# A routed expert layer: the routing weights are spread over the partitions by DMA instead of by a matrix product, and the shared expert's tiles come first

### Which function is being tuned?

```python
scores = softmax(xf @ gate_w.T); biased = scores + gate_b
_, idx = top_k(biased, 2)
rw = zeros((T, 8)).at[arange(T)[:, None], idx].add(take_along_axis(scores, idx, -1))
h = silu((xf @ w1[e] + b1[e]) * (xf @ w3[e] + b3[e]))       # every expert e, every token
y = sum_e rw[:, e] * (h_e @ w2[e] + b2[e])                  # routed
z = silu((xf @ sw1 + sb1) * (xf @ sw3 + sb3)) @ sw2 + sb2   # shared
x = x + y + z
```

### Which lines change?

The routing weights of a chunk (9 rows of 512, the ninth is 1.0 for the shared expert) are turned in fp32, copied to `rwT`, and stored in a small DRAM array. For each tile that holds routed experts, one or two transfers on SyncE's queue read the row of its expert from DRAM into up to 128 partitions of one of three SBUF buffers (256 KB in all for a tile), up to three tiles ahead. The 0/1 product goes, and so do the cuts of the weights and of b2 into bf16 parts; b2 enters by one fp32 product at the end of a chunk. The two tiles with the shared expert's columns lead each chunk and are scaled by 0.5 alone. SyncE's queue also carries the 5120 KB of the second expert layer's weights, before in one transfer as soon as attention is done, now in eight of 640 KB, one after the transfers of each expert tile from the 37th on.

```diff
-        rw = sb("rw", [P, TILES, E0])
-        rw3 = sb("rw3", [P, TILES, 3 * PART], BF16)
-        rwrem = sb("rwrem", [P, TILES, E0])
+        rw = sb("rw", [P, TILES, E0 + 1])
         moe_region.at = layer_place = region_start + region_size - 4 * 5 * TILES * E1
-        b2_parts = moe_region("b2_parts", [3 * PART, 3, D], BF16)
-        b2_rem = moe_region("b2_rem", [3 * PART, D])
-        rw3T = sb("rw3T", [3 * PART, TILES * P], BF16)
+        SPREADS = 3
+        spread = moe_region("spread", [P, SPREADS, N])
+        rwT = sb("rwT", [E0 + 1, 2, N])
+        rw_rows = nc.dram_tensor("rw_rows", [E0 + 1, TILES * P], F32).ap()
...
+        LOAD_FROM = 37
         wh = wh_all[:, :, 0:2 * P]
+        SHARED_TILES = HT - E0 * HID0 // P
+        assert E0 * HID0 % P == 0
+        ORDER = tuple(range(HT - SHARED_TILES, HT)) + tuple(range(HT - SHARED_TILES))
+
+        def tile_at(n):
+
+            c, i = divmod(n, HT)
+            return c, ORDER[i]
+
+        def spread_number(n):
+
+            c, i = divmod(n, HT)
+            return c * (HT - SHARED_TILES) + i - SHARED_TILES if i >= SHARED_TILES else None
+
+        def experts_of(k):
+
+            for e in range(k * P // HID0, (k * P + P - 1) // HID0 + 1):
+                yield e, max(e * HID0 - k * P, 0), min((e + 1) * HID0 - k * P, P)
+
+        def spread_transfers(r):
+
+            tiles = HT - SHARED_TILES
+            return sum(len(list(experts_of(m % tiles))) for m in range(r % SPREADS, r + 1, SPREADS))
...
-                st.step(dve.tensor_tensor(rw[:, tl, :], gate[:, tl, :], rest[:, tl, 0:E0], ALU.mult))
-
-                st.step(dve.tensor_copy(rw3[:, tl, 0:E0], rw[:, tl, :]))
-                st.step(dve.tensor_tensor(rwrem[:, tl, :], rw[:, tl, :], rw3[:, tl, 0:E0], ALU.subtract))
-                st.step(dve.tensor_copy(rw3[:, tl, PART:PART + E0], rwrem[:, tl, :]))
-                st.step(dve.tensor_tensor(rwrem[:, tl, :], rwrem[:, tl, :], rw3[:, tl, PART:PART + E0], ALU.subtract))
-                dve.tensor_copy(rw3[:, tl, 2 * PART:2 * PART + E0], rwrem[:, tl, :]).then_inc(rw_ready, 1)
+                dve.tensor_tensor(rw[:, tl, 0:E0], gate[:, tl, :], rest[:, tl, 0:E0], ALU.mult).then_inc(rw_ready, 1)
...
             def copy_routing(c):
                 dve.wait_ge(rw_turned, c + 1)
-                dve.tensor_copy(rw3T[:, chunk_cols(c)], psb[0:3 * PART, SHARED, 0:N]).then_inc(rw3T_ready, 1)
-
-            def split_b2():
-                loaded_for(dve, "ffn0")
-                st.step(dve.tensor_copy(b2_parts[:, 0, :], w["b2"][:, :]))
-                st.step(dve.tensor_tensor(b2_rem[:, :], w["b2"][:, :], b2_parts[:, 0, :], ALU.subtract))
-                st.step(dve.tensor_copy(b2_parts[:, 1, :], b2_rem[:, :]))
-                st.step(dve.tensor_tensor(b2_rem[:, :], b2_rem[:, :], b2_parts[:, 1, :], ALU.subtract))
-                dve.tensor_copy(b2_parts[:, 2, :], b2_rem[:, :]).then_inc(b2_split, 1)
...
             def weigh(n):
-                dve.wait_ge(spread_ps, n + 1)
                 if n >= 2:
                     dve.wait_ge(h_ready, n - 1)
-                dve.scalar_tensor_tensor(hbuf[:, n % 2, :], zbuf[:, n % 2, :], 0.5, ps[:, SHARED, :],
-                                         ALU.mult, ALU.mult).then_inc(zr_ready, 1)
+                r = spread_number(n)
+                if r is None:
+                    dve.tensor_scalar(hbuf[:, n % 2, :], zbuf[:, n % 2, :], 0.5, None, ALU.mult).then_inc(zr_ready, 1)
+                else:
+                    dve.wait_ge(spread_in[r % SPREADS], 16 * spread_transfers(r))
+                    dve.scalar_tensor_tensor(hbuf[:, n % 2, :], zbuf[:, n % 2, :], 0.5, spread[:, r % SPREADS, :],
+                                             ALU.mult, ALU.mult).then_inc(zr_ready, 1)
 
             def gated(n):
-                k = n % HT
+                k = tile_at(n)[1]
...
-                if s == SLOTS:
-                    split_b2()
...
+        def spread_sp(sp):
+            def store_routing(c):
+                sp.wait_ge(rwT_ready, c + 1)
+                sp.dma_start(rw_rows[:, chunk_cols(c)], rwT[:, c % 2, :]).then_inc(rw_stored, 16)
+                sp.wait_ge(rw_stored, 16 * (c + 1))
+
+            def spread_weights(n, r):
+                c, k = tile_at(n)
+                if r >= SPREADS:
+                    tiles = HT - SHARED_TILES
+                    c0, i0 = divmod(r - SPREADS, tiles)
+                    sp.wait_ge(zr_ready, c0 * HT + SHARED_TILES + i0 + 1)
+                for e, a, b in experts_of(k):
+                    sp.dma_start(spread[a:b, r % SPREADS, :],
+                                 rw_rows[e:e + 1, chunk_cols(c)].to_broadcast([b - a, N])
+                                 ).then_inc(spread_in[r % SPREADS], 16)
+
+            def load_experts(i):
+                if i == 0:
+                    sp.wait_ge(A.x_updated, CHUNKS + 1)
+                es = slice(i * QUAD, (i + 1) * QUAD)
+                sp.dma_start(w["wexp1"][:, es, :], t["wexp1"][:, es, :]).then_inc(loads["experts1"], 16)
+
+            for n in range(EXPERT_TILES):
+                if n % HT == SHARED_TILES:
+                    store_routing(n // HT)
+                r = spread_number(n)
+                if r is not None:
+                    spread_weights(n, r)
+                if LOAD_FROM <= n < LOAD_FROM + QUADS:
+                    load_experts(n - LOAD_FROM)
...
             def turn_routing(c):
                 pe.wait_ge(rw_ready, c + 1)
-                shared_free(rw3T_ready, c + 1)
+                shared_free(rwT_ready, c + 1)
                 for j in range(TPC):
-                    last = pe.transpose(psb[0:3 * PART, SHARED, j * P:(j + 1) * P], rw3[:, c * TPC + j, :],
-                                        identb[:, :])
+                    last = pe.transpose(ps[0:E0 + 1, SHARED, j * P:(j + 1) * P], rw[:, c * TPC + j, :], ident[:, :])
                 last.then_inc(rw_turned, 1)
-
-            def spread_routing(n):
-                c, k = divmod(n, HT)
-                if k == 0:
-                    pe.wait_ge(rw3T_ready, c + 1)
-                shared_free(zr_ready, n + 1)
-                pe.matmul(ps[:, SHARED, :], w["sel0"][:, k * P:(k + 1) * P], rw3T[:, chunk_cols(c)], start=True,
-                          stop=True).then_inc(spread_ps, 1)
...
             def down(n):
-                c, k = divmod(n, HT)
-                if k == 0:
-                    if c == 0:
-                        pe.wait_ge(b2_split, 1)
-                    else:
-                        pe.wait_ge(yT_ready, c)
-                    for part in range(3):
-                        pe.matmul(ps[:, DOWN, :], b2_parts[:, part, :], rw3T[:, chunk_cols(c)], start=(part == 0),
-                                  stop=False, skip_group_check=True)
+                c, k = tile_at(n)
+                first, final = n % HT == 0, n % HT == HT - 1
+                if first and c > 0:
+                    pe.wait_ge(yT_ready, c)
+                if final:
+                    pe.wait_ge(rwT_ready, c + 1)
+                    pe.matmul(ps[:, DOWN, :], w["b2"][0:E0 + 1, :], rwT[:, c % 2, :], start=False, stop=False,
+                              skip_group_check=True)
                 pe.wait_ge(h_ready, n + 1)
-                pe.matmul(ps[:, DOWN, :], w["wexp0"][:, k, 2 * P:3 * P], hT[:, n % 2, :], start=False,
-                          stop=(k == HT - 1), skip_group_check=True).then_inc(h_used, 1)
+                pe.matmul(ps[:, DOWN, :], w["wexp0"][:, k, 2 * P:3 * P], hT[:, n % 2, :], start=first, stop=final,
+                          skip_group_check=True).then_inc(h_used, 1)
...
-                if 1 <= n <= EXPERT_TILES:
-                    spread_routing(n - 1)
...
-            sp.wait_ge(A.x_updated, CHUNKS + 1)
-            sp.dma_start(w["wexp1"].ap(), t["wexp1"]).then_inc(loads["experts1"], 16)
+            spread_sp(sp)
```

More of the change, by code:

```diff
@@ L109, in build @@
         for name, ap in t.items():
-            if name in ("x", "ctx", "ctxT", "head_ind", "seq_sel", "sel1"):
+            if name in ("x", "ctx", "ctxT", "head_ind", "seq_sel", "sel0", "sel1"):
                 continue
@@ L275, in build @@
         logits, l_centred, l_exp, rw_ready = sem("logits"), sem("l_centred"), sem("l_exp"), sem("rw_ready")
-        rw_turned, rw3T_ready, b2_split = sem("rw_turned"), sem("rw3T_ready"), sem("b2_split")
+        rw_turned, rwT_ready, rw_stored = sem("rw_turned"), sem("rwT_ready"), sem("rw_stored")
+        spread_in = [sem(f"spread_in{i}") for i in range(SPREADS)]
         xh_ready, x_split, wh_ready, w_split = sem("xh_ready"), sem("x_split"), sem("wh_ready"), sem("w_split")
-        up_ps0, gate_ps0, spread_ps, up_ready = sem("up_ps0"), sem("gate_ps0"), sem("spread_ps"), sem("up_ready")
+        up_ps0, gate_ps0, up_ready = sem("up_ps0"), sem("gate_ps0"), sem("up_ready")
         z_ready, tanh_done, act_ready, zr_ready = sem("z_ready"), sem("tanh_done"), sem("act_ready"), sem("zr_ready")
@@ L496, in choose @@
```

(30 more changed lines are left out.)

### Where does the old version spend its time?

How to read it: one execution, slowest core, us unless ns; L and a number is a source line. 1 busy time by engine, 2 the same in 40 slices (tenths; PEclk the granted TensorE clock), 3 DMA queues, 4 the chain that set the end, 5 groups by cost and what they waited for, 6 DMA issues and landing times.

```text
span 547.2 us, 7140 instructions
## 1 busy us (share of the span) xinstructions
PE 365.3 (67%) x2542; PEld 249.0 (46%) x2542; DVE 257.0 (47%) x720; ACT 197.1 (36%) x337; POOL 247.9 (45%) x260
## 2 busy tenths in 40 slices
PE   2899799989998998798797357772341262444400
PEld 1566576756665755465462034552241262444300
DVE  8356476658756774436353023447849111111203
ACT  1444447766666665535463331220110020111000
POOL 4932513362445326532544800322400577877770
PEclk9756669999999999959798855555555666666755
DMA  6960000000000000720002100000110223333346
GB/s 182 335 197 2 1 1 1 1 1 1 1 1 1 1 1 2 281 103 0 1 2 54 33 7 1 0 0 0 39 38 1 56 61 44 47 45 47 30 37 230
DMA packets 20697, 25.84 MB, mean 47 GB/s; under 512 B 6515, under 2 KB 16083, under 8 KB 20277
## 3 DMA queue, kind: packets, MB, share of 16 engines
q1 hardware_dynamic: 12792, 18.48, 10.2%
q0 software_dynamic: 6144, 4.72, 6.4%
q10 hardware_dynamic: 1728, 2.23, 1.2%
HBM read 18.52 MB, written 6.77 MB: 46 GB/s over the span
## 4 chain that ended last, share of the span: by engine, by line
POOL 15%; PE 13%; DVE 10%; issue 5%; DMA 4%; ACT 3%; SPq 0%; ACTq 0%; DVEq 0%; POOLq 0%
POOL sums L1333 8%; POOL slots L1323 5%; PE ps L1135 3%; PE ps L1160 2%; DMA sums<-y_late,slot_row 1%; PE ps L986 1%; DMA sums_in<-sums 1%; DVE zbuf L534 1%; PE ps L1138 1%; PE ps L900 1%; ACT hact L648 1%; PE ps L901 1%; ACT up_a L657 1%; DMA fg_r<-gates 1%; PE ps L226 1%
## 5 line engine op out<-in xcount | busy, mean ns | idle before, releaser
L391 POOL TENSOR_TENSOR hT<-hact,hbuf 128x512 f32<-128x512 f32 x52 | 66.3, 1275 | 127.4 <-DVE hbuf L525 96.5
L885 PE MATMUL ps<-hT,wexp_sb 128*128 128x512 f32 x104 | 55.9, 620 | 2.2 <-POOL hT L391 2.2
L534 DVE SCALAR_TENSOR_TENSOR zbuf<-ps,b_sb,up_a 128x512 f32<-128x512 f32 x52 | 39.0, 750 | 36.5 <-ACT up_a L657 30.7
L856 PE MATMUL ps<-xh,wh 128*128 128x512 f32 x104 | 53.8, 517 | 0.0
L525 DVE SCALAR_TENSOR_TENSOR hbuf<-zbuf,ps 128x512 f32<-128x512 f32 x52 | 35.6, 685 | 33.9 <-PE ps L850 31.5
L648 ACT ACTIVATE hact<-zbuf 128x512 f32<-128x512 f32 x52 | 32.8, 631 | 49.6 <-DVE zbuf L534 49.6
L1323 POOL DMA_INDIRECT slots<-slot_rows,slot_row x32 | 31.0, 968 | 42.2 <-DVE slot_row L1426 32.8
L857 PE MATMUL ps<-xl,wh 128*128 128x512 f32 x104 | 43.0, 414 | 0.0
L657 ACT ACTIVATE up_a<-ps,b_sb 128x512 f32<-128x512 f32 x52 | 35.5, 682 | 20.2 <-PE ps L858 19.8
L858 PE MATMUL ps<-xh,wl 128*128 128x512 f32 x104 | 42.7, 411 | 0.0
L1514 PE MATMUL ps<-ident_sb,slots 128*128 128x128 f32 x32 | 8.4, 414 | 45.5 <-DMA slots<-slot_rows,slot_row 45.5
(11 more groups left out here) (215 smaller groups left out, 782.5 us busy)
## 6 DMA issues: line engine op xcount, KB each, us to landing
wexp_sb<-in_wexp SPq DMA_DIRECT2D x1, 5120.0 KB, 16.3
wexp_sb<-in_wexp SPq DMA_DIRECT2D x1, 2496.0 KB, 10.4
sums<-zeros SPq DMA_DIRECT2D x2, 1088.0 KB, 8.5
wl_raw<-in_wexp SPq DMA_DIRECT2D x1, 1664.0 KB, 7.4
x_sb<-in_x SPq DMA_DIRECT2D x4, 256.0 KB, 5.1
ctxT_sb<-in_ctxT ACTq DMA_DIRECT2D x4, 256.0 KB, 6.5
ctx_tok<-in_ctx SPq DMA_DIRECT2D x1, 1024.0 KB
slot_rows<-rows_all SPq DMA_DIRECT2D x4, 256.0 KB, 2.3
```

The lines of the kernel that those rows point to most:

```text
L391: pool.tensor_tensor(hT[:, n % 2, :], hact[:, n % 2, :], hbuf[:, n % 2, :], ALU.mult).then_inc(h_ready, 1)
L534: dve.scalar_tensor_tensor(zbuf[:, n % 2, :], ps[:, GATE, :], w["b3"][:, k:k + 1], up_a[:, n % 2, :], ALU.add, ALU.mult).then_inc(z_ready, 1)
L856: pe.matmul(o, high, xh[:, cols], start=True, stop=False, skip_group_check=True)
L885: pe.matmul(ps[:, DOWN, :], w["wexp0"][:, k, 2 * P:3 * P], hT[:, n % 2, :], start=False, stop=(k == HT - 1), skip_group_check=True).then_i ...
```

### How long did it take before?

| | before |
|---|---|
| time, median of 3 runs | 543.64 us (542.97 to 544.64) |
| profiled execution: its own time, its span | 549.03 us, 547.2 us |
| PE busy over the span | 365.3 us (67%) |
| DVE busy | 257.0 us (47%) |
| ACT busy | 197.1 us (36%) |
| POOL (GpSimd) busy | 247.9 us (45%) |
| weights of the second expert layer, one transfer of 5120 KB | 16.3 us |

### Faster or slower?

Run time went down by 1.1%.

The changed kernel takes 538.85 us (537.68 to 540.26, 4 runs) against 544.14 us for the kernel before (542.97 to 549.4, 4 runs): a ratio of 0.9894, 95% interval 0.9845 to 0.9943. That ratio is 5.8 us of 544.14, with an interval of 3 to 8 us. Ratios are formed from the fast runs of both kernels and not from the two medians, so that they can differ a little from the quotient of the medians. The profiled execution took 540.26 us, its span is 538.4 us, 8.8 us less than the span before.

A forecast was written before the change was run, and what follows sets the result against it. TensorE was taken to bound the tiles beside attention, a VectorE and ScalarE loop the later ones. Savings of 6 + 1.5 less 0.5 us lost gave 7 us less, 536.6 us, between 531.0 and 543.0 us.

The forecast's parts named there:

- The loop that paces the late tiles: After the first 31 tiles: z on VectorE, tanh and add on ScalarE, next up, z again paces a tile, 2.69 us.
- 6 us beside attention: First 31 tiles, TensorE the limit: 0.22 us less a tile, 6.8 us in all, of which 6 counted as saved.
- a twentieth of idle time: Tiles beside attention: a twentieth of the stretch is idle for other reasons, so 6 of 6.8 us count.
- 1.5 us in the late tiles: The 21 later tiles: the saved product hides behind ScalarE and VectorE, except at half clock, about 1.5 us gained.
- gives slack rather than time: Expert tiles: VectorE's waits for the spread product vanish, which was claimed to give slack and no time.
- 0.5 us lost for the transfers: Before each chunk's first routed tile: store and spread, about 5 us, covered by two shared tiles; last chunk loses 0.5 us.
- The prediction's rival: 44 routed tiles: late transfers hold z back 0.3 us each, costing 13 us against 7 gained, 549.6 us; slower given 0.11.

### Why was the prediction right in its time and wrong in its stages?

The main cause: TensorE is spared one product of 0.22 us in each of 52 expert tiles. With that product put back, unread and without any new wait, the 52 tiles took 211.7 us in the profile, against 212.0 us before the change and 208.1 us after it. By the timed runs that kernel stood at 0.9963 of the time before (0.9887 to 1.0039) instead of 0.9894 (0.9845 to 0.9943); these intervals overlap. With filler work that holds TensorE's clock up, the same step is clear of noise: 0.9791 (0.9756 to 0.9825) with the product put back, 0.9671 (0.9600 to 0.9742) without it. The gain is small because falls of TensorE's clock took half of it or more back. The kernel before with the same filler stood at 0.9877, so that the change is then worth 2.1% (0.9671 / 0.9877 = 0.979) instead of 1.1%, and 9.9 us instead of 3.9 us over the 52 tiles in the profiles. The times alone don't make the doubling certain, as the intervals of 2.1% and 1.1% overlap.

- **The time.** Forecast 536.6 us (531 to 543), measured 538.85 us; forecast 7 us less, measured 5.8 us less by a ratio of 0.9894 (0.9845 to 0.9943). That these lie close is luck: beside attention the forecast was 9.5 us too good (6 us saved, 3.5 us lost in the profile), in the late tiles 5.9 us too poor (1.5 us against 7.4 us).
- **The loop that paces the late tiles.** The prediction read 2.69 us from one z to the next, through tanh, the add and the up copy, without TensorE. That holds: 268.42 to 271.11 us in the changed kernel is 2.69 us again.
- **6 us beside attention: this step failed.** The prediction multiplied 31 tiles by 0.22 us and counted 6 of the 6.8 us, for a twentieth of idle time (which by itself would leave 6.5). The product was worth 3.5 us there as the kernel stood and 4.35 us with the clock held up, two thirds of the 6.8. But the stretch became 3.5 us longer, 139.6 instead of 136.1 us. The waits of TensorE for GpSimd's normalised rows, which were 1.0 to 1.6 us, grew to 1.7 to 3.0 us, and behind each of the four the granted clock fell to half for some microseconds (0.57 over 112 to 116 us, where the kernel before has 1.00 behind the same wait). With the clock held up the stretch took 132.5 us in the changed kernel and 137.1 us in the kernel before. The prediction had looked at the idle twentieth as lost time only; it never asked how near those waits were to costing the clock.
- **Why the waits grew.** They were 11.5 us in six before the change and 16.7 us after it. Counted from the operation by which VectorE writes the variance of the rows, TensorE was done with its work ahead of the wait 3.0 us earlier (27.7 instead of 30.7 us in the six together), and GpSimd's rows came 2.2 us later (44.4 instead of 42.2). Work that is taken from TensorE just ahead of such a wait turns into waiting: in the first wait TensorE was done after 6.14 us before, after 5.52 us with the change, and after 6.14 us again with the product put back. With it put back the six waits were 16.9 us all the same, since GpSimd's rows came later still (46.5 us). The transfers are not the reason: with nearly all of them left out the waits were 17.3 us.
- **Why GpSimd's rows came later.** The weighing on VectorE now reads both factors from SBUF. Started while GpSimd's product ran, it took 1.26 us instead of 0.69, and GpSimd's next operation, which started meanwhile, 1.47 us instead of 1.03; over six chunks GpSimd's two operations ahead of the wait took 27.8 us instead of 25.4. No run isolated the overlap, since none put the weighing's factor back into PSUM without the product. The Trainium skill, "SBUF — State Buffer", section "SBUF: two separate sides", says that a VectorE operation with two SBUF inputs and a GpSimd operation that reads SBUF exclude each other on a port that they share. The trace agrees in part: the weighing at 224.34 us ended 0.54 us after GpSimd's product, as if it had waited for it, but one at 108.50 us beside GpSimd's operation at 107.98 kept 0.68 us, and that one 1.04 us.
- **1.5 us in the late tiles: this step was far too small.** They gained 7.4 us, 68.5 instead of 75.9, and as much with the product put back (68.6), so that the product was not the reason. The prediction said that the end of the waits around the shared PSUM bank "gives slack rather than time". With filler products in both, and the product in both, the late tiles took 65.6 us against 69.7 us, 4.1 us less, and the waits of TensorE for that bank's readers in this stretch are 4.3 us in one and none in the other. The bank waits were not taken away alone, and a part of them came back as waits for GpSimd's rows (3.9 us instead of 2.3), so that their share in the 4.1 us stays open. The other 3 us go with the clock: the filler products shortened the late tiles by 6.2 us in the kernel before and by 3.0 us in the changed one with the product. Without them TensorE ran at half clock from about 231 to 245 and 265 to 272 us before, and from about 229 to 235 and 259 to 263 us after the change.
- **The clock as such.** In the changed kernel idle stretches of 1.7 to 3.8 us were followed by the lower of the two levels, 1.2 GHz, and two fp32 products of 0.86 us ahead of each wait kept it at the higher, 2.4 GHz: the granted clock was 1.00 over all tiles and the kernel took 0.9671 of the time before instead of 0.9894. The Trainium skill, "TensorE: Matmul & The Clock Gate", section "HAM oscillation — how this bites in real kernels", tells of the same with waits for transfers between bursts of products: the array is throttled to half and the next burst starts slow. Here the waits are for another engine, and the trace agrees: clock 1.00 up to the wait at 110 us, 0.57 after it.
- **0.5 us lost for the transfers.** VectorE waited 0.7 us for one, in all. The prediction's rival, transfers that land late and hold z back by 0.3 us in each of 44 tiles, did not come, though those of 256 KB took 3.4 us instead of the 2.3 assumed, and one behind the pieces of weights 8.1 us. The order is what saves it: with the shared expert's tiles last VectorE waited 20.8 us, and the kernel ran at 1.0098 of the time before (1.0010 to 1.0185).

### What carries over to other kernels?

Work taken from the limiting engine is worth its duration only if the engine's waits stay as short as they were; work taken away just ahead of a wait that another engine ends becomes waiting. Look at every idle stretch of TensorE in the trace, and if one is close to those behind which the clock falls, price the fall as well. A bank or buffer that serves several users in program order costs waits that the product in it does not show: list what ended each wait at that product before calling them slack. When a factor moves from PSUM to SBUF, look at what GpSimd does at that time.

### What was not expected of the hardware?

- Useless products made both kernels faster: the one before to 0.9877 of its time (0.9834 to 0.9921), the changed one from 0.9894 to 0.9671.
- The clock did not fall after idle stretches of 1.64, 1.03, 1.62 and 1.53 us for xn in the kernel before, but did after one of 1.68 us in the changed one (148.16 us), and in the kernel with nearly all transfers left out it stayed at 1.00 after 2.37 us (116.43 us), where it fell after 2.34 us (112.38 us) in the changed kernel. So the length of one wait alone does not tell.
- Before tile 0 two executions with the same work stood 4.7 us apart, 73.80 us at a granted clock of 0.78 and 78.49 us at 0.67.
